# A two-layer graph network on one core: eleven counted and five gathered tiles per period in layer 0, with one-hots by VectorE alone and a rearranged first stage

## The diff under test

Eleven tiles of each period are counted and five gathered (130 gathers in place of 156). A tile's window of targets goes from 12 to 11, so a tile has 275 keys in place of 300; the pairs of tiles go from five to six, the last with one tile. All one-hots of `lo` and of the keys are made by VectorE, the keys with one scalar compare per tile on an fp16 copy of the numbers. The rows of layer 0 use all five slots of the ring. The weights are loaded by SyncE's queue. The check on the tile starts moves to GpSimd, after a copy of them by ScalarE; ScalarE rounds the first part of the features chunk by chunk while it normalises, and VectorE makes the first rest before the keys are ready.

```diff
-UNIT = 10
+UNIT = 11
-PAIRS = UNIT // 2
-TILE_WINDOW = 12
+PAIRS = -(-UNIT // 2)
+TILE_WINDOW = 11
-UNIT_WINDOW = 92
-GATHERED_WINDOW = 60
+UNIT_WINDOW = 100
+GATHERED_WINDOW = 56
-RING_SLOTS = (4, 2, 3, 0, 1)
+def pair_tiles(pair):
+    return range(2 * pair, min(2 * pair + 2, UNIT))
+def pair_blocks(pair):
+    return range(BLOCKS * pair // PAIRS, BLOCKS * (pair + 1) // PAIRS)
 def ring_slot(group):
-    return RING_SLOTS[group % RING]
+    return (PERIODS + group) % RING
...
# SyncE
+            for dst_ap, src_ap in ((w_self_sb[:], w_self), *edge_weights, (w1_sb[:], w1), (w2_sb[:], w2),
+                                   (b1_col, b1), (b2_col, b2), (gamma_col, gamma), (beta_col, beta)):
+                sp.dma_start(dst_ap, src_ap).then_inc(weights_loaded, 16)
+            sp.wait_ge(consts_made, 1)
+            sp.dma_start(w_neigh_sb[0:FEAT, 0:FEAT], w_neigh).then_inc(weights_loaded, 16)
...
# GpSimd
             def gather_unit(u):
-                if u >= SLOTS:
-                    pool.wait_ge(scattered[0], u - SLOTS + 1)
+                if u >= RING:
+                    pool.wait_ge(scattered[0], u - RING + 1)
...
+            pool.wait_ge(starts_copied, 1)
+            chain(nc.gpsimd.tensor_copy(starts_i[:], starts_row[:, 0:N_TILES]), 10)
...
+            nc.gpsimd.tensor_copy(check_columns(4), starts_row[:, N_TILES:]).then_inc(checks_made, 1)
...
-                    if group < RING and slot < SLOTS:
-                        pool.wait_ge(scattered[0], PERIODS - (PERIODS - 1 - slot) % SLOTS)
+                    if group < RING:
+                        pool.wait_ge(scattered[0], PERIODS - RING + group + 1)
...
# VectorE
-            dve.wait_ge(starts_done, 1)
-            chained(nc.vector.tensor_copy(starts_i[:], starts_ps[0:1]))
...
+            nc.vector.tensor_copy(key_numbers[:], numbers_f)
+            dve.wait_ge(checks_made, 1)
             chained(nc.vector.tensor_reduce(odd_f[:], checks[:], AX, ALU.max))
             chained(nc.vector.tensor_scalar(odd_i[:], odd_f[:], 0.0, None, ALU.is_gt))
             nc.vector.drain().then_inc(routing_ready, 1)
+            split_features(0)
             dve.wait_ge(sources_ready, 1)
...
             def unit_onehots(u, half):
-                tiles = slice(half * HALF_UNIT, (half + 1) * HALF_UNIT)
+                tiles = slice(HALF_UNIT, UNIT) if half else slice(0, HALF_UNIT)
...
-                if half == 1:
-                    compare(lo_onehot[:, u % 2, tiles], numbers_ps[:, 0:TILE], lo[:, first + tiles.start:first + tiles.stop])
-                compare(key_onehot[:, u % 2, tiles], numbers_ps, key[:, first + tiles.start:first + tiles.stop]
-                        ).then_inc(key_onehot_ready, 1)
+                compare(lo_onehot[:, u % 2, tiles], numbers_ps[:, 0:TILE],
+                        lo[:, first + tiles.start:first + tiles.stop])
+                for j in range(tiles.start, tiles.stop):
+                    last = nc.vector.tensor_scalar(key_onehot[:, u % 2, j], key_numbers[:],
+                                                   key[:, first + j:first + j + 1], None, ALU.is_equal)
+                last.then_inc(key_onehot_ready, 1)
...
                     gathered_onehot(0)
-                    split_features(0)
                     split_features(1)
...
# ScalarE
+            def first_part(c):
+                here = chunk_blocks(c)
+                act.wait_ge(h_dve, c + 1)
+                act.wait_ge(h_act, c + 1)
+                nc.scalar.copy(h_parts[:, here, 0, 0:FEAT], h[:, here]).then_inc(part_made, 1)
             for c in range(N_CHUNKS):
                 deviations(0, c)
                 normalise(x_sb, 0, c)
+                if c == 2:
+                    act.wait_ge(starts_done, 1)
+                    nc.scalar.copy(starts_row[:], psum[0:1, 0, 0:N_TILES + 4]).then_inc(starts_copied, 1)
+                if c > 0:
+                    first_part(c - 1)
+            first_part(N_CHUNKS - 1)
...
-                for j in range(HALF_UNIT):
-                    lo_distances(0, j)
-                lo_onehots(0)
...
-                for i in range(3):
-                    round_part(i)
+                round_part(1)
                 for u in range(PERIODS):
                     for pair in range(PAIRS):
                         copy_counts(u, pair)
-                        if u + 1 < PERIODS:
-                            if pair == 0:
-                                act.wait_ge(lo_onehot_ready, u + 1)
-                            lo_distances(u + 1, pair)
-                    if u + 1 < PERIODS:
-                        lo_onehots(u + 1)
+                    if u == 0:
+                        round_part(2)
...
# TensorE
-                        multiply_blocks(u - 1, range(pair * BLOCKS_PER_PAIR, (pair + 1) * BLOCKS_PER_PAIR))
+                        multiply_blocks(u - 1, pair_blocks(pair))
```

More of the change, by code:

```diff
@@ L72 @@
 KEYS = BLOCKS * TILE_WINDOW
-BLOCKS_PER_PAIR = BLOCKS // PAIRS
 ROUNDING = 1.5 * 2 ** 23
@@ L78 @@
 assert N_NODES - CENTRE <= 2048
-assert KEYS <= BANK and BLOCKS == PAIRS * BLOCKS_PER_PAIR
+assert KEYS <= BANK
 CHUNK_BOUNDS = (0, 5, 10, 15, 19, 22, BLOCKS)
@@ L260, in gnn_two_layers @@
         starts_diag = sb("starts_diag", [QUADS, N_TILES + 4])
+        starts_row = sb("starts_row", [1, N_TILES + 4])
         starts_i = sb("starts_i", [1, N_TILES], i32)
@@ L285, in gnn_two_layers @@
         key_onehot = shared[:, 0:2 * UNIT * KEYS].rearrange("p (i t n) -> p i t n", i=2, t=UNIT)
-        lo_distance = sb("lo_distance", [TILE, HALF_UNIT, TILE], fp16)
+        key_numbers = sb("key_numbers", [TILE, KEYS], fp16)
         lo_onehot = shared[:, 2 * UNIT * KEYS:2 * UNIT * (KEYS + TILE)].rearrange("p (i t n) -> p i t n", i=2, t=UNIT)
@@ L399, in gnn_two_layers @@
         starts_done = sem("starts_done")
+        starts_copied = sem("starts_copied")
+        checks_made = sem("checks_made")
         routing_ready = sem("routing_ready")
@@ L405, in gnn_two_layers @@
         key_onehot_ready = sem("key_onehot_ready")
-        lo_distance_made = sem("lo_distance_made")
-        lo_onehot_ready = sem("lo_onehot_ready")
         counted = sem("counted")
@@ L458, in _ @@
                                  node_major(x)[p0:p1, chunk_blocks(c)]).then_inc(x_loaded[c], 16)
+            edge_weights = [(w_edge_sb[row:row + EDGE_FEAT], w_edge) for row in EDGE_ROWS] + [
+                (w_edge_sb[row + EDGE_FEAT:row + EDGE_FEAT + 1], b_edge) for row in EDGE_ROWS]
+            for dst_ap, src_ap in ((w_self_sb[:], w_self), *edge_weights, (w1_sb[:], w1), (w2_sb[:], w2),
[3 more added lines that the diff above has]
+            sp.dma_start(w_neigh_sb[0:FEAT, 0:FEAT], w_neigh).then_inc(weights_loaded, 16)
             for layer in range(2):
@@ L523, in gather_unit @@
                     nc.gpsimd.indirect_dma_start(
-                        out=rows[:, u % SLOTS, j, 0:FEAT], out_offset=None, in_=tables[0],
+                        out=rows[:, u % RING, j, 0:FEAT], out_offset=None, in_=tables[0],
                         in_offset=bass.IndirectOffsetOnAxis(ap=src_idx[:, tile:tile + 1], axis=0),
-                    ).then_inc(gathered[0][u % SLOTS], 16)
+                    ).then_inc(gathered[0][u % RING], 16)
             def chain(instruction, n):
@@ L545, in _, with check_columns, check_reach @@
             nc.gpsimd.tensor_tensor(key[:], block_of[:], dst_f[:], ALU.add).then_inc(sources_ready, 1)
+            pool.wait_ge(starts_copied, 1)
+            chain(nc.gpsimd.tensor_copy(starts_i[:], starts_row[:, 0:N_TILES]), 10)
+            n_checks = [0]
+            def check_columns(n):
+                n_checks[0] += n
+                return checks[0:1, n_checks[0] - n:n_checks[0]]
+            def check_reach(first, tiles, stride, window, n):
+                count = N_TILES // stride
+                last = first + tiles - 1
+                made = check_columns(count)
+                chain(nc.gpsimd.tensor_tensor(
+                    made, starts_row[:, last:last + (count - 1) * stride + 1:stride],
+                    starts_row[:, first:first + (count - 1) * stride + 1:stride], ALU.subtract), n)
+                chain(nc.gpsimd.tensor_scalar(made, made, -float(window - TILE_WINDOW), None, ALU.add), n + 1)
+            chain(nc.gpsimd.tensor_tensor(check_columns(N_TILES - 1), starts_row[:, 0:N_TILES - 1],
+                                          starts_row[:, 1:N_TILES], ALU.subtract), 11)
+            check_reach(0, TILES_PER_GROUP, TILES_PER_GROUP, WINDOW, 12)
+            check_reach(0, UNIT, PERIOD, UNIT_WINDOW, 14)
+            check_reach(UNIT, GATHERED, PERIOD, GATHERED_WINDOW, 16)
+            chain(nc.gpsimd.tensor_tensor(check_columns(PERIODS), needed_starts[0:1],
+                                          starts_row[:, 0:(PERIODS - 1) * PERIOD + 1:PERIOD], ALU.subtract), 18)
+            nc.gpsimd.tensor_copy(check_columns(4), starts_row[:, N_TILES:]).then_inc(checks_made, 1)
+            assert n_checks[0] == checks.shape[1]
```

(46 more changed lines are left out.)

## What the kernel has to compute

```python
N_NODES, N_EDGES, FEAT = 3125, 53125, 96          # edges sorted by dst
h = relu(layernorm(x))
# layer 0: mean of the neighbours' features, two weights
agg = segment_sum(h[src], dst); deg = segment_sum(1, dst)
x = x + (agg / max(deg, 1)) @ W.T + h @ B.T
h = relu(layernorm(x))
# layer 1: messages with an edge term, MLP, batch norm over the nodes
msg = relu(h[src] + edge_attr @ We + be)
g = h + segment_sum(msg, dst)
g = relu(g @ W1 + b1) @ W2 + b2
x = x + relu((g - mean(g, 0)) * rsqrt(var(g, 0) + 1e-5) * gamma + beta)
```

## The kernel as it stood

| | |
|---|---|
| median of the timed runs | 703.79 us |
| profiled execution, its own time | 700.3 us |
| its span | 698.4 us |
| granted TensorE clock, mean | 0.941 |
| busy: PE, weight load | 588.9, 491.6 us |
| busy: DVE, ACT, POOL | 458.1, 399.2, 509.4 us |
| indirect gathers, layer 0 and layer 1 | 156 and 318 |
| first gather, first gather of layer 1, first from the full table | 27.97, 227.62, 268.75 us |

### One profiled run, no edit

One profiled execution on the slowest core, in us unless ns is written; L12 is line 12 of the kernel. 1 busy time (PEld: TensorE's weight loads), 2 busy tenths in 40 slices (PEclk: granted clock), 3 DMA queues, 4 the chain that ended last, 5 costly groups with the idle time before them and its releaser, 6 DMA issues.

```text
span 698.4 us, 13925 instructions
## 1 busy us (share of the span) xinstructions
PE 588.9 (84%) x5005; PEld 491.6 (70%) x5005; DVE 458.1 (66%) x1241; ACT 399.2 (57%) x754; POOL 509.4 (73%) x528
## 2 busy tenths in 40 slices
PE   0039989788888869999999999989898899998864
PEld 0029878687787756778788888877776777777654
DVE  6777878777877758975666675665555655465224
ACT  3458858687767631466576585474555555555113
POOL 9387777777777777777777777777777777777740
PEclk9999999999988989999999999998999999999875
DMA  6511113121315225223232223232322222222212
GB/s 147 109 31 41 41 41 68 41 68 41 68 41 121 40 50 111 53 66 74 66 82 65 71 72 82 67 74 60 73 67 66 65 67 67 66 65 66 56 28 70
DMA packets 42278, 46.22 MB, mean 66 GB/s; under 512 B 26791, under 2 KB 30047, under 8 KB 42203
## 3 DMA queue, kind: packets, MB, share of 16 engines
q0 software_dynamic: 16192, 24.90, 18.3%
q1 hardware_dynamic: 20681, 12.54, 7.0%
q10 hardware_dynamic: 5329, 7.81, 3.3%
HBM read 40.69 MB, written 4.51 MB: 65 GB/s over the span
## 4 chain that ended last, share of the span: by engine, by line
POOL 28%; PE 19%; issue 10%; DVE 3%; ACT 2%; DMA 1%; DVEq 0%; POOLq 0%
POOL rows L586 28%; PE psum L1471 7%; PE psum L1424 4%; PE psum L1404 3%; PE psum L1488 2%; ACT pull_distance L1283 1%; DMA pulled_src<-pulled_sources 1%; PE psum L1445 1%; PE psum L1456 1%; DVE shared L825 1%; PE psum L1700 1%; DVE message L764 0%; DMA rows<-feature_table,src_idx 0%; PE psum L1548 0%; ACT message L1268 0%
## 5 line engine op out<-in xcount | busy, mean ns | idle before, releaser
L586 POOL DMA_INDIRECT rows<-feature_table,src_idx x318 | 308.8, 971 | 97.5 <-issue 96.0
L1471 PE MATMUL psum<-h_parts,shared 125*128 125x288 bf16 x1650 | 215.5, 290 | 1.3 <-DVE message L792 1.3
L1471 PEld LDWEIGHTS psum<-h_parts,shared 125*128 125x128 f16 x1650 | 163.9, 100 | 47.9 <-issue 4.7
L523 POOL DMA_INDIRECT rows<-feature_table,src_idx x156 | 152.1, 975 | 56.3 <-issue 55.4
L1268 ACT ACTIVATE message<-message 128x384 f32<-128x384 f32 x96 | 49.2, 520 | 124.8 <-DVE message L764 113.5
L1630 PE MATMUL psum<-h_parts_space,shared 125*120 125x291 bf16 x650 | 109.8, 302 | 0.0
L1283 ACT ACTIVATE pull_distance<-centred_src,constants_sb 125x384 f16<-125x384 f16 (+1 forms) x192 | 96.9, 575 | 20.8 <-DVE centred_src L807 20.1
L825 DVE TENSOR_SCALAR shared<-centred_src,constants_sb 125x384 f16<-125x384 f16 (+2 forms) x432 | 106.9, 322 | 1.3 <-PE psum L1471 0.3
L764 DVE TENSOR_TENSOR message<-rows,psum 128x384 f32<-128x384 f32 x96 | 42.3, 481 | 80.6 <-DMA rows<-feature_table,src_idx 70.5
L1617 PE MATMUL psum<-shared 128*128 128x300 f16 x260 | 59.9, 315 | 41.2 <-ACT shared L1169 21.1
L1630 PEld LDWEIGHTS psum<-h_parts_space,shared 125*120 125x120 f16 x650 | 89.3, 142 | 6.1
(11 more groups left out here) (124 smaller groups left out, 561.7 us busy)
## 6 DMA issues: line engine op xcount, KB each, us to landing
rows<-feature_table,src_idx POOLq DMA_INDIRECT x474, 2.5
edges<-edge_attr SPq DMA_DIRECT2D x104, 64.0 KB
pulled_src<-pulled_sources ACTq DMA_DIRECT2D x24, 187.5 KB
x_sb<-early_sources ACTq DMA_DIRECT2D x4, 500.0 KB
feature_table<-h SPq DMA_DIRECT2D x6, 210.0 KB
x_sb<-x SPq DMA_DIRECT2D x3, 210.0 KB
early_table<-h SPq DMA_DIRECT2D x3, 210.0 KB
out<-x_mid SPq DMA_DIRECT2D x3, 210.0 KB
```

What stands on the lines that cost most here:

```text
L523: nc.gpsimd.indirect_dma_start(out=rows[:, u % SLOTS, j, 0:FEAT], out_offset=None, in_=tables[0], in_offset=bass.IndirectOffsetOnAxis(ap=s ...
L586: nc.gpsimd.indirect_dma_start(out=rows[:, slot, j, 0:FEAT], out_offset=None, in_=table, in_offset=bass.IndirectOffsetOnAxis(ap=index[:, t ...
L1471: last = nc.tensor.matmul(psum[:, bank, 0:3 * FEAT], pull_onehot[set_of(group) % 2][:, b, tile * TILE:(tile + 1) * TILE], h1_parts[:, b].r ...
```

## A guess before measuring

Layer 0 was taken to be bound by GpSimd's gathers and the nearly equal TensorE and VectorE loop; 13 us from its periods plus 5 us from the first stage gave 18 us, hence 686 us, range 676 to 698 in 8 of 10 cases.

## Measured

Faster: a run takes 0.97% less time than it did.

The kernel takes 696.71 us (median of 13 runs, 694.02 to 699.89) where the kernel before takes 702.96 us (13 runs): a ratio of 0.9903, 95% interval 0.9886 to 0.992. That is 6.3 us less; forecast were 18 (686 us). The time lies inside the stated range of 676 to 698 us, but less than half of the forecast gain came. The profiled execution took 695.79 us, its span is 694.0 us.

The account below looks back on a forecast made before the run.

Parts of the forecast that it names:

- the first stage: Start of layer 0: the third feature part no longer waits behind both splits and comes about 5 us sooner.
- I put the period 0.5 us shorter, 13 us in all: Layer 0's loop: less work on VectorE, ScalarE and TensorE shortens each period by 0.5 us, 13 us in all.
- its count columns stay: TensorE in layer 0: counting costs the same columns, 11 x 275 against 10 x 300, while the scatter loses 0.2 us.
- ScalarE's spared work: ScalarE in layer 0: five distances of 0.41 us and their closing pass go, so its copies come promptly.
- Layer 1 is unchanged, so the shift reaches the end: Layer 1: its work stays the same, so the 18 us gained by layer 0's end reach the kernel's end.
- That neither GpSimd nor the loop alone would help: Layer 0: GpSimd and the TensorE and VectorE loop nearly agree in pace, so only relieving both helps; no separate size.
- The 32.5 us taken from GpSimd: GpSimd in layer 0: 26 fewer gathers at 1.25 us each save 32.5 us, after which it waits for the others.
- VectorE's compares: VectorE per period: scalar key compares, longer `lo` and smaller target one-hots together take an estimated 0.1 to 0.3 us less.
- GpSimd's fifth group of layer 1 comes at least as much sooner: Layer 1: GpSimd's fifth group of gathers comes sooner by at least the 18 us gained at layer 0's end.
- The rival: VectorE in layer 0: compares take 322 ns each, periods lengthen 0.9 us, 18 us are lost, about 722 us; slower 0.07.

## Afterwards

### Why the prediction was right in its direction and wrong in its size

The main cause of the measured 6.3 us: the end is set by GpSimd's chain of gathers in layer 1, and that chain begins when two things are there: GpSimd itself, free of layer 0's gathers, and the early table, which the loop of TensorE, VectorE and ScalarE completes. Before, GpSimd came at 227.6 us, and the table was usable at about 225.8 us, an estimate from the issue of its last write at 220.98 us and the 4.86 us that the gather followed that write by in the changed kernel (3.0 to 5.6 us in the traces in which GpSimd waited for the table). So the two bounds lay 1 to 4 us apart. Less for one of them alone meets the other: with 26 gathers left out of the kernel before it took 702.33 us against 702.09, with the new first stage alone 701.08 against 702.73, and with the first stage and VectorE's one-hots, but all 156 gathers, 702.86 against 702.73. With the first stage, VectorE's one-hots and 26 gathers left out it took 688.01 us against 702.09. The change itself does not leave these gathers out but counts an eleventh tile for them, and that costs the loop about half of this gain. In it the chain begins at 219.9 us, 7.8 us sooner.

**The failed step is the loop: "I put the period 0.5 us shorter, 13 us in all".** From the second period's scatter to the last one's the kernel took 191.6 us before and 191.2 us after. The relief was there, and the eleventh tile took it back. With the new first stage alone that stretch took 192.5 us. With VectorE's one-hots as well, ten tiles counted and one of the six gathers of a period left out, it took 185.2 us, 7.3 us less. With the eleventh tile it took 191.2 us, 6.0 us more. The prediction priced that tile in VectorE's compares and put it at nothing elsewhere ("its count columns stay"). Each of these stretches is read from one trace; for the kernel before, the same with 26 gathers left out, and the new first stage alone, whose loops do the same work, they differ by 1 us. Two things were missed:

- In the ordinary periods, the 19 in which no neighbour term is worked out, TensorE and VectorE are about evenly loaded (busy for 117.4 and 105.7 of 125.9 us in the changed kernel, and VectorE stands besides for results of its own), so a gain on one becomes a wait for the other. With four of five scatter matmuls left out, 0.7 us per period, these periods shrank from 125.9 to 125.0 us, and TensorE's wait for VectorE's sum rose from 6.9 to 20.5 us. With the key compares left out, 2.0 us of VectorE's busy time per period, they shrank to 123.7 us, and VectorE's wait for the products rose from 9.9 to 41.1 us. The change itself took the scatter's 0.17 us (1.16 to 0.99), and the ordinary periods fell by 3.1 us, 0.16 each.
- In the five periods after a neighbour term ScalarE's spared work (2.8 us a period of distances and their closing pass) did not make its copies prompt, because its lateness there is not load: the count copies are queued behind a square root that waits up to 9.1 us for VectorE's statistics. TensorE's wait for the copies from 50 to 250 us rose from 9.0 to 16.3 us, while it was 10.1 and 9.8 us in the changed kernel with ten tiles counted, with all gathers and with 26 left out. The five periods went from 62.6 to 65.3 us (58.8 and 62.0 in those two runs). With six pairs in place of five, less of TensorE's work stands ahead of the wait and more behind it: four of six pairs in place of three of five. That this is why the eleventh tile lengthens these periods is argued and not shown. That the queue holds them up is shown: with the square root moved behind three of the copies they took 53.8 us and the kernel 687.79 us against 702.09.

**"Layer 1 is unchanged, so the shift reaches the end"** held only in part. The first gather from the full table comes 7.4 us sooner, the last gather 4.2 us (673.87 to 669.65 us), and the timed medians differ by 6.3 us. From the one gather to the other it took 405.1 us before and 408.3 after; GpSimd waited 4.1 us there for messages to be summed, where it had waited 1.5. The same stretch took 407.8 us in the kernel before with 26 gathers left out, and 402.6 us in the changed kernel with ten tiles, so it varies by about as much as was lost here. What makes it vary was not taken apart.

**That neither GpSimd nor the loop alone would help** was right, and the runs above show it. The 32.5 us taken from GpSimd were right too, and that it would then wait: 10.6 us for free slots in the ring that holds its gathered rows and 14.6 us for the early table.

**VectorE's compares** were sized well. Forecast were 0.1 to 0.3 us less per period. Key, `lo` and target one-hots took 88.9 + 21.2 + 13.6 = 123.7 us before and 63.6 + 45.7 + 11.3 = 120.6 us after, 0.12 us per period; a scalar compare of 275 fp16 columns takes 0.22 us. The Trainium skill, in "VectorE: DVE Perf Modes", section "The perf-mode tier table", gives a `tensor_scalar` on bf16 data in SBUF the fourfold rate and a `tensor_tensor` with a PSUM operand the single one. The trace agrees in direction, with fp16 data: a tile's keys took 1710/5 = 342 ns for 300 columns from PSUM and take 222 ns for 275 from SBUF.

**The first stage** was forecast at 5 us, by way of the third feature part, which would come 5 us sooner. The size held, but by luck, for the way did not: that part is made only 2.3 us sooner (42.97 to 40.70 us), and the counting even starts later (35.6 us in place of 32.8). What comes sooner are ScalarE's copies of the counts. Before, the first copy stood in ScalarE's queue behind the rounding of all three parts and began at 45.08 us, with TensorE waiting 11.8 us for it; after, the third rounding stands behind the first period's copies, which begin at 36.31 us. The first scatter comes 8.2 us sooner, the second 6.8 and the last 7.2. With the new first stage alone the second came 5.0 us sooner and the last 4.0; there TensorE waited 2.2 us for one-hots that ScalarE made behind the third rounding, and that VectorE makes in the changed kernel.

**"GpSimd's fifth group of layer 1 comes at least as much sooner"** as the end of layer 0 held: 7.4 us against 7.2.

**The rival** (compares of 322 ns each, 722 us) did not come: 322 ns is the mean duration of instructions that overlap (VectorE's one-hots for layer 1), and their busy time divided by the count, 247 ns, was the price to take. This also shows in the new compares, with a mean of 292 ns and 222 ns busy.

The Trainium skill, in "Perfetto Trace Analysis", section "Identifying the Most-Contended Engine", says to optimize the engine of the highest occupancy first, and to judge TensorE by its MFU and the busy share of its weight loads, not by its matmuls. By occupancy and weight loads the profile of before names GpSimd (73% against 70%). The traces agree that its stream came last to layer 1; the run with 26 of its gathers left out shows that relieving it alone was worth nothing.

### What to carry to other kernels

Where two streams meet at one point, read both arrival times there, from the last write of the shared data and the first read of it: the nearer the two, the less either is worth alone, and the gain of both is what the slower of the two new arrivals allows. Work that is moved from one stream to the other has to be priced in every engine and every kind of period of the stream that takes it: here the eleventh tile cost about 7 us of the 14 that the rest of the change would have given. An engine that has work taken from it is relieved only where its lateness is load; a wait in its own queue ahead of the work that others need stays, and moving that wait cost one reordering and gave about as much again as the whole change (ratio 0.9809 in place of 0.9903). In a loop of two about evenly loaded engines, price a saving only after looking at what the other does in the same period.

### What the runs showed of the hardware

- A gather's instruction stretches beside VectorE's long subtraction. Two lines of the timeline of the changed kernel:

```profile
38.02 2.64 DVE L726 TENSOR_TENSOR h2T_space<-h2T_space,h_parts_space 125x2400 f32<-125x2400 f32 x1
38.32 3.16 POOL L540 DMA_INDIRECT rows<-feature_table,src_idx  x1 [0.30 <-issue]
```

  It took 3.16 us where its neighbours take 0.94. Beside the scalar compares in fp16 a gather became only a little longer: between 50 and 200 us its mean was 944 ns before, 963 ns after, and 947 ns with the key compares left out, so these compares cost a gather about 2%. The Trainium skill, in "GPSIMD Engine Reference", section "Key points", says that GpSimd shares its SBUF interfaces with VectorE and that instructions with two SBUF inputs, or in a mode with two ports, contend with it. The lines above agree, with two SBUF inputs; the compares agree in direction, though which mode they ran in no trace shows.
- A wait of 2.64 to 2.76 us in TensorE's stream was followed by about 3 us at a granted clock of 0.50 in four periods of the changed kernel: four product matmuls took 1.18 us there and 0.67 us at full clock. The wait is not needed for the fall: with the count copies moved ahead of the square root, the clock fell in the first of these periods behind a wait of 1.62 us, and stayed low for 5.4 us.
